# Preparing the first batch of an attention and mixture-of-experts kernel with a bank for every projection

### What is the reference?

```python
mod = (silu(c) @ wmod).reshape(4, 6, 1, 128)          # shift, scale and gate for both halves of the block
sa, ca, ga, sb, cb, gb = (mod[:, i] for i in range(6))
ga = (2 * (ga >= 0) - 1) * maximum(abs(ga), 0.25)      # gb likewise
h = layernorm(x) * (1 + ca) + sa
q = einsum(h, q_a, q_b); k = einsum(h, k_a, k_b)       # low rank, 16 heads of 8
v = h @ v_w.T + v_b
att = softmax(causal(q @ k.T / sqrt(8)))
x = x + ga * ((att @ v) @ o_w.T + o_b)
h = layernorm(x) * (1 + cb) + sb
x = x + gb * moe(h)                                    # 8 experts, 2 for each row, and a shared one
```

### What does the change do?

For batch 0 alone, the shared bank and its eight turns are given up. The transposed inputs of both halves go to banks 2 and 3, the q projections to 4 and 5, the k projections to 6 and 7, v again to 2 and 3. ScalarE's copies and the splits get separate buffers for each half (`start_qf`, `start_rest`, `start_parts`). The first loads are cut up and reordered (x in halves, the two modulation columns needed first, q's low-rank weights before k's). q is folded and projected, then k, then v; the other modulation columns and the gates come behind them. VectorE takes three of the four splits and then the modulation, gates and folded output weights. SP issues all four stores, then q's loads, then k's. Later batches keep their order; only counts of their waits are renumbered.

```diff
-TURN0 = len(PREP) + 1
+TURN0 = 1
...
+        start_qf = [qf, probs[:, 3840:4864].rearrange("p (a t) -> p a t", a=2)]
+        start_rest = [rest, probs[:, 4864:5888].rearrange("p (a t) -> p a t", a=2)]
+        start_parts = [parts, probs[:, 5888:7424].bitcast(BF16).rearrange("p (a b t) -> p a b t", a=2, b=3)]
...
+        def start_split(eng, c, side):
+            n = 2 * side + c
+            f, r, pt = start_qf[c], start_rest[c], start_parts[c]
+            eng.wait_ge(start_read, 2 + n + 1)
+            eng.tensor_tensor(r[:, side, :], f[:, side, :], pt[:, side, 0, :], ALU.subtract).then_inc(start_step[n], 1)
+            eng.wait_ge(start_step[n], 1)
+            eng.tensor_copy(pt[:, side, 1, :], r[:, side, :]).then_inc(start_step[n], 1)
+            eng.wait_ge(start_step[n], 2)
+            eng.tensor_tensor(pt[:, side, 2, :], r[:, side, :], pt[:, side, 1, :], ALU.subtract)\
+                .then_inc(start_step[n], 1)
...
         def _(sp):
-            sp.dma_start(x_sb[:, 0:TT, :], xt[:, 0:TT, :]).then_inc(x_first, 16)
+            sp.dma_start(cT_sb[:, :], cT).then_inc(mod_loaded, 16)
+            sp.dma_start(x_sb[:, 0:4, :], xt[:, 0:4, :]).then_inc(x_first[0], 16)
+            sp.dma_start(wm[:, 0:2 * D], wmod[:, 0:2 * D]).then_inc(mod_loaded, 16)
+            sp.dma_start(x_sb[:, 4:TT, :], xt[:, 4:TT, :]).then_inc(x_first[1], 16)
+            sp.dma_start(wv[:, :], vwT).then_inc(v_loaded, 16)
...
-            for c in range(2):
-                for side in range(2):
-                    store_parts(0, c, side)
             for side in range(2):
-                sp.wait_ge(parts_stored[side], 2 * PART_BYTES)
-            load_slot(0, 0)
+                for c in range(2):
+                    sp.wait_ge(start_step[2 * side + c], 3)
+                    dst = parts_dram[0:1, side, :, :, :, :].rearrange("b j g d (h t) -> (b g d h) j t", h=HG)
+                    sp.dma_start(dst[:, :, CH * c:CH * c + CH], start_parts[c][:, side, :, :])\
+                      .then_inc(parts_stored[side], 16)
+            sp.wait_ge(parts_stored[0], 2 * PART_BYTES)
+            load_slot(0, 0, (0,))
+            sp.wait_ge(parts_stored[1], 2 * PART_BYTES)
+            load_slot(0, 0, (1,))
             load_slot(0, 1)
...
         def _(act):
...
+            for side in range(2):
+                for c in range(2):
+                    act.wait_ge(start_filled, 2 + 2 * side + c + 1)
+                    bank, scale = ps[4 + 2 * side + c], (SCALE, 1.0)[side]
+                    act.activation(start_parts[c][:, side, 0, :], bank[:, :], ACT.Copy, scale=scale)
+                    act.activation(start_qf[c][:, side, :], bank[:, :], ACT.Copy, scale=scale).then_inc(start_read, 1)
...
         def _(pe):
...
+            def project(side, w):
+                pe.wait_ge(qk_copied, side + 1)
+                for c in range(2):
+                    pe.wait_ge(start_read, c + 1)
+                    mm(ps[4 + 2 * side + c][:, :], w[:, :], hT[:, c, :], start=True, stop=True).then_inc(start_filled, 1)
+
+            pe.wait_ge(consts_made, 4)
+            for c in range(2):
+                pe.wait_ge(norm_done, c + 1)
+                for n in range(4):
+                    m = tr(ps[2 + c][:, P * n:P * n + P], xn[:, c, n, :], ident[:, :])
+                m.then_inc(start_filled, 1)
+                if c == 0:
+                    pe.wait_ge(silu_done, 1)
+                    for j in range(2):
+                        m = mm(ps[1][:, B * j:B * j + B], wm[:, D * j:D * j + D], silu[:, 2, :], start=True, stop=True)
+                    m.then_inc(mod_filled, 1)
+            fold(0, qaT_sb, qbd)
+            project(0, wq)
+            fold(1, kaT_sb, kbd)
+            project(1, wk)
+            pe.wait_ge(v_loaded, 16)
+            for c in range(2):
+                for n in range(4):
+                    m = mm(ps[2 + c][:, P * n:P * n + P], hT[:, c, P * n:P * n + P], wv[:, :], start=True, stop=True)
+                m.then_inc(start_filled, 1)
+            pe.wait_ge(small_loaded, 16 * 4)
+            for j in range(2, 6):
+                m = mm(ps[1][:, B * j:B * j + B], wm[:, D * j:D * j + D], silu[:, 2, :], start=True, stop=True)
+            m.then_inc(mod_rest_filled, 1)
+            pe.wait_ge(silu_spread, 1)
+            pe.wait_ge(start_read, 6)
+            for bank, j in ((4, 2), (5, 5), (6, 3), (7, 4)):
+                for b in range(B):
+                    m = mm(ps[bank][:, D * b:D * b + D], siluB[:, b, :], wm[:, D * j:D * j + D],
+                           start=True, stop=True)
+            m.then_inc(gates_filled, 1)
...
             pe.wait_ge(o_folded, 1)
+            pe.wait_ge(start_read, 8)
             for s in first_rows():
...
             for side, w in enumerate((wq, wk)):
+                dve.wait_ge(qk_folded, side + 1)
                 dve.tensor_copy(w[:, :].rearrange("p (g d h) -> p g h d", g=NG, d=HD),
                                 ps[0][:, D * side:D * side + D].rearrange("p (g h d) -> p g h d", g=NG, h=HG))\
                     .then_inc(qk_copied, 1)
...
+                if side == 0:
+                    start_split(dve, 1, 0)
+            start_split(dve, 0, 1)
+            start_split(dve, 1, 1)
...
```

More of the change, by code:

```diff
@@ L483, in adaln_block @@
         waited_dve = sem("waited_dve")
-        x_first = sem("x_first")
+        x_first = [sem("x_first0"), sem("x_first1")]
+        mod_loaded = sem("mod_loaded")
+        v_loaded = sem("v_loaded")
+        start_filled = sem("start_filled")
+        start_read = sem("start_read")
+        start_step = [sem("start_split0"), sem("start_split1"), sem("start_split2"), sem("start_split3")]
         x_rest = sem("x_rest")
         small_loaded = sem("small_loaded")
-        lowrank_loaded = sem("lowrank_loaded")
+        lowrank_loaded = [sem("q_lowrank_loaded"), sem("k_lowrank_loaded")]
         lowrank_zeroed = sem("lowrank_zeroed")
@@ L496, in adaln_block @@
         qk_folded = sem("qk_folded")
+        silu_spread = sem("silu_spread")
+        mod_rest_filled = sem("mod_rest_filled")
         qk_copied = sem("qk_copied")
@@ L616, in split @@
             elif n == 1:
-                eng.wait_ge(split_step[side], 2 * (2 * b + c) + 1)
+                eng.wait_ge(split_step[side], 2 * (2 * (b - 1) + c) + 1)
                 eng.sem_inc(waited_pool if eng is nc.gpsimd else waited_dve, 1)
@@ L620, in split, with load_parts @@
             else:
-                eng.wait_ge(split_step[side], 2 * (2 * b + c) + 2)
+                eng.wait_ge(split_step[side], 2 * (2 * (b - 1) + c) + 2)
                 eng.tensor_tensor(parts[:, side, 2, :], rest[:, side, :], parts[:, side, 1, :], ALU.subtract)\
                     .then_inc(split_done[side], 1)
+        def start_split(eng, c, side):
[8 more added lines that the diff above has]
+                .then_inc(start_step[n], 1)
+        def load_parts(eng, b, q, sides):
+            for i in range(3):
+                at = slice(3 * HD * i, 3 * HD * (i + 1))
+                if 0 in sides:
+                    q_part = parts_dram[bass.ds(b, 1), 0, i, q, :, :].rearrange("b d f -> (b d) f")
+                    eng.dma_start(QS[at, HG * T * q:HG * T * (q + 1)], q_part.unsqueeze(1).broadcast_to([HD, 3, HG * T]))\
+                       .then_inc(slot_loaded[q], 16)
+                if 1 in sides:
+                    k_parts = parts_dram[bass.ds(b, 1), 1, :, q, :, :].rearrange("b j d f -> (b d) j f")
+                    eng.dma_start(KS[at, HG * T * q:HG * T * (q + 1)], k_parts).then_inc(slot_loaded[q], 16)
         def units(b, q):
@@ L639, in _ @@
                 sp.dma_start(KS[r:r + 1, :], ones16[:, :]).then_inc(ones_stored, 16)
-            sp.dma_start(cT_sb[:, :], cT).then_inc(small_loaded, 16)
-            sp.dma_start(wm[:, :], wmod).then_inc(small_loaded, 16)
-            sp.dma_start(wv[:, :], vwT).then_inc(small_loaded, 16)
+            sp.dma_start(wm[:, 2 * D:6 * D], wmod[:, 2 * D:6 * D]).then_inc(small_loaded, 16)
             sp.dma_start(wo[:, :], owT).then_inc(small_loaded, 16)
@@ L654, in store_parts, with load_slot @@
             def store_parts(b, c, side):
-                sp.wait_ge(split_done[side], 2 * b + c + 1)
+                sp.wait_ge(split_done[side], 2 * (b - 1) + c + 1)
                 dst = parts_dram[bass.ds(b, 1), side, :, :, :, :].rearrange("b j g d (h t) -> (b g d h) j t", h=HG)
                 sp.dma_start(dst[:, :, CH * c:CH * c + CH], parts[:, side, :, :]).then_inc(parts_stored[side], 16)
[L659 to L668, removed]
+            def load_slot(b, q, sides=(0, 1)):
+                load_parts(sp, b, q, sides)
             def prefill(b, n):
@@ L882, in dispatch_tile @@
                                                     rows[:, n - n0, r, :], None).then_inc(rows_sent, 16)
-            pool.wait_ge(x_first, 16)
             norm(0, 0)
             norm(0, 1)
[L887 to L890, removed]
+            start_split(pool, 0, 0)
```

(99 more changed lines are left out.)

### What does the profiler show before the change?

One profiled execution on the slowest core, in us unless ns is written; L12 is line 12 of the kernel. 1 busy time (PEld: TensorE's weight loads), 2 busy tenths in 40 slices (PEclk: granted clock), 3 DMA queues, 4 the chain that ended last, 5 costly groups with the idle time before them and its releaser, 6 DMA issues.

```text
span 882.5 us, 17879 instructions
## 1 busy us (share of the span) xinstructions
PE 801.2 (91%) x5450; PEld 470.5 (53%) x5450; DVE 558.4 (63%) x1251; ACT 479.6 (54%) x994; POOL 354.9 (40%) x488
## 2 busy tenths in 40 slices
PE   4739999999899999699999999988799999999985
PEld 4413345444344454244445445533487899999952
DVE  3169877777877887667878788785326044444427
ACT  0200567756766756467656666567535355555514
POOL 3200233322234344323523735424777445555530
PEclk9955799999999999699999999998999999999998
DMA  5152411453322453321354200013311212222228
GB/s 110 36 161 53 145 57 56 128 158 101 89 74 61 120 145 103 84 60 55 93 145 128 73 3 1 2 47 94 135 52 53 67 53 71 66 72 67 64 74 216
DMA packets 87409, 74.40 MB, mean 84 GB/s; under 512 B 10080, under 2 KB 81515, under 8 KB 84898
## 3 DMA queue, kind: packets, MB, share of 16 engines
q1 hardware_dynamic: 80386, 63.83, 26.2%
q0 software_dynamic: 4544, 8.47, 3.0%
q10 hardware_dynamic: 2400, 1.11, 0.7%
HBM read 36.88 MB, written 36.93 MB: 84 GB/s over the span
## 4 chain that ended last, share of the span: by engine, by line
PE 72%; ACT 6%; DMA 6%; DVE 5%; issue 5%; POOL 3%; SPq 2%; ACTq 1%; POOLq 0%; DVEq 0%
PE bank L1172 14%; PE bank L1281 14%; PE bank L1265 11%; PE bank L1391 8%; PE bank L1373 8%; ACT probs L1031 5%; PE bank L1176 3%; POOL routed_rows L880 3%; DMA QK<-qk_parts 2%; PE bank L1147 2%; PE bank L1319 2%; PE bank L1291 2%; PE bank L1329 1%; DMA probs<-in_kb 1%; PE bank L1365 1%
## 5 line engine op out<-in xcount | busy, mean ns | idle before, releaser
L1510 DVE TENSOR_REDUCE rowmax<-bank 128x1 f32<-128x512 f32 (+3 forms) x608 | 363.1, 656 | 112.0 <-PE bank L1176 67.8
L1031 ACT ACTIVATE probs<-bank 128x512 f32<-128x512 f32 (+1 forms) x608 | 300.9, 593 | 114.5 <-PE bank L1265 106.3
L1172 PE MATMUL bank<-QK 72*128 72x512 bf16 (+3 forms) x768 | 222.8, 350 | 20.4 <-DMA QK<-qk_parts 18.4
L1265 PE MATMUL bank<-QK 75*128 75x512 bf16 (+3 forms) x768 | 211.4, 338 | 17.7 <-ACT probs L1031 10.6
L1281 PE MATMUL bank<-probs,vg 128*32 128x512 f32 (+3 forms) x1536 | 149.3, 505 | 1.5 <-POOL probs L909 1.5
L1172 PEld LDWEIGHTS bank<-QK 72*128 72x128 bf16 x768 | 69.0, 101 | 134.8 <-DVE rowmax L1510 57.1
L909 POOL TENSOR_SCALAR_AFFINE_SELECT probs<-probs 128x512 f32<-128x512 f32 x128 | 82.0, 651 | 134.2 <-ACT probs L1031 124.3
L1265 PEld LDWEIGHTS bank<-QK 75*128 75x128 bf16 x768 | 72.4, 101 | 98.3 <-ACT probs L1031 61.0
L960 POOL DMA_INDIRECT routed_results<-QK x78 | 76.4, 979 | 79.2 <-DVE QK L1801 65.9
L1176 PE MATMUL bank<-maskb,identb 128*128 128x128 bf16 (+2 forms) x352 | 91.2, 259 | 0.0
L852 POOL TENSOR_SCALAR gparts<-gmax 128x32 bf16<-128x32 f32 x16 | 4.7, 293 | 191.3 <-DVE gmax L1517 191.3
(11 more groups left out here) (193 smaller groups left out, 790.4 us busy)
## 6 DMA issues: line engine op xcount, KB each, us to landing
routed_rows<-empty_row SPq DMA_DIRECT2D x48, 390.0 KB, 4.2
QK<-qk_parts SPq DMA_DIRECT2D x96, 192.0 KB
qk_parts<-parts SPq DMA_DIRECT2D x16, 384.0 KB, 2.7
QK<-routed_rows SPq DMA_DIRECT2D x39, 130.0 KB, 2.2
QK<-routed_results SPq DMA_DIRECT2D x16, 256.0 KB, 5.3
v_all<-in_down_w SPq DMA_DIRECT2D x8, 256.0 KB
probs<-in_up_w SPq DMA_DIRECT2D x1, 2048.0 KB
out<-QK SPq DMA_DIRECT2D x8, 256.0 KB, 2.3
```

The lines of the kernel that those rows point to most:

```text
L1031: act.activation(pr4[:, u % PR, h:h + pack(w), 0:w], exp_bank[XBANK[nx][0]][:, 0:w * pack(w)].rearrange("p (h t) -> p h t", h=pack(w)), AC ...
L1172: m = mm(bank[:, w * n:w * n + w], QS4[0:KA, q % NG, h0 + n, P * i:P * i + P], KS4[0:KA, q % NG, h0 + n, c0:c0 + w], start=n == 0 or not d ...
L1265: m = mm(exp_bank[bank][:, w * n:w * n + w], KS4[0:KB, q, h + n, P * j:P * j + P], QS4[0:KB, q, h + n, t0:t0 + w], start=True, stop=True)
L1510: dve.tensor_reduce(rowmax[:, q % 2, h0:h0 + nh, i, c0 // CH], row_bank[RBANK[NR * (q % NG) + f][0]][:, 0:w * nh].rearrange("p (h s) -> p ...
```

### What were the times without the change?

| | |
|---|---|
| median of 3 runs | 882.58 us (880.36 to 885.52) |
| profiled execution, its time | 884.71 us |
| its span in the profile | 882.5 us |
| TensorE busy (PE) | 801.2 us, 91% |
| VectorE busy (DVE) | 558.4 us, 63% |
| ScalarE busy (ACT) | 479.6 us, 54% |
| GpSimd busy (POOL) | 354.9 us, 40% |

### What happened to the run time?

Change in run time: -1.5%.

The kernel after took 872.49 us (median of 4 runs, 871.33 to 873.58) against 883.98 us for the kernel before beside it (880.36 to 885.52): a ratio of 0.985, with a 95% interval of 0.9809 to 0.989. In the first set the profiled execution took 871.89 us with a span of 870.0 us, 12.5 us less than before. Busy times hardly moved (TensorE 794.5 us, VectorE 560.1, ScalarE 479.6): work was not removed, it starts earlier.

What follows compares the result with a forecast made beforehand. The prediction took a serial start to bound the kernel: the first row would start near 45 instead of 60 us, 15 us less, a little lost to crowded queues, giving 868 us, range 861 to 874.

Steps and rivals of the forecast that it cites:

- The start bounds the kernel: Start of batch 0: the first score matmul waits until 60.18 us, and a shift of the first row shifts the end.
- The transposes start near 9.5 us: Start of TensorE's preparation: transposes begin near 9.5 us, ahead of the projections, v and gates.
- The last split: End of the preparation's splits, ahead of the stores and loads: put near 31 us.
- The loads land near 43: q loads issued behind all four stores, with ten microseconds from first load's issue to landing: about 43 us.
- the folded weights end at 43 to 49 and last: Folded output weights, hidden before at 53.03: end at 43 to 49 us, probably after the loads; first row near 45.
- 24 to 30 us of TensorE: Folding, transposes, modulation, projections, v and gates: 30 us slow, 24 with later ones faster; gates end at 35 to 41.
- VectorE's tail behind the gates: VectorE's work between the gates' end and the folded output weights: about 8 us more.
- reordering rather than removing work: Batch 0's preparation: TensorE no longer waits for each read before the next projection; work is reordered, hardly removed.
- The other side: Rival in the score rows: an earlier start keeps clock 0.50 through the next 30 us, adding about 25, to 893; slower 0.03.

### Why was the prediction right, and where it was not?

**The main cause.** The kernel became faster because the score rows of the first batch start 13.5 us earlier (46.67 in place of 60.18 us), and they do so mainly because TensorE no longer waits for ScalarE's read after each step of the preparation. With only these waits put back into the changed kernel, the first row came at 54.77 us, 8.1 us later, and side by side on one chip it took 881.39 us (0.9941 of the kernel before) where the changed kernel took 868.69 us (0.9783). Two smaller parts: the gate matmuls moved behind both halves, alone in the old kernel, brought the first row 2.66 us forward, with no change of the time beyond its interval; the first loads put back into their old order cost the changed kernel 3.2 us at the first row. These parts were measured in different surroundings, so that they come near to 13.5 in sum (14.0) is no proof that they add. VectorE's larger share of the splits and the earlier issue of q's loads were not taken back by themselves.

**The start bounds the kernel, and a shift of the first row shifts the end.** This was the prediction's premise, and it was right in the main. The first row moved by 13.5 us, the profiled span by 12.5, the medians by 11.5 in one set of runs and by 17.6 in another. On the way the distance wavers: the same store of row maxima came 13.2 us earlier in the first batch (110.94 against 124.09), 9.6 earlier in the third (384.14 against 393.72), and the first read of routed rows 12.5 earlier (686.02 against 698.56). With the waits of one bank put back, the two comparisons gave some 3 us (from two different sets of runs) and 12.7 us (side by side) at the end, for 8.1 and 8.75 us at the first row, so the share that arrives is not known closely.

**The transposes start near 9.5 us.** This step failed: they started at 12.81. It took x to be there as early as before, when the statistics of the whole of it began at 6.45. The first half's statistics did start at 5.99, but the second half landed only at 10.02, 7.8 us behind its issue, and VectorE normalizes only after both halves' statistics, so the later half counted. Why it took so long is not shown: the modulation columns ahead of it in the queue are not enough of a reason, as with the first loads back in their old order, where these columns come behind it, it took 7.7 us as well. The last split ended at 34.1 where 31 was predicted, and the first row came at 46.7 and not near 45.

**The loads land near 43, the folded weights end at 43 to 49 and last.** The order and the figures came out, 44.53 and 46.45, but with some luck. The loads were 3.1 us late at the split and made up half of it, with 10.4 us from the split to the landing where 12 were allowed. For the weights, a start at 9.5 with 24 to 30 us of TensorE ends at 33.5 to 39.5; the prediction put 35 to 41 there, 1.5 us more with no term for it, and 24 is reached only if all four projections are fast, not the later ones alone. From the first transposes to the end of the gates TensorE took 26.06 us: 21.64 of matmuls, less than the sum's 24, and 4.42 of pauses, for which the sum had no term. So a late start and unforeseen pauses were made up by shorter matmuls. The prediction took TensorE's matmuls slow or fast by two rows of the old trace, 2.07 us for a projection at 24 us and 1.1 later. In the changed kernel the first projections of q and of k took 2.09 us each, the second ones 1.70 and 1.44, and the gates 3.84 where they had taken 5.30 to 5.50. VectorE's tail behind the gates was 7.6 us (38.87 to 46.45) where about 8 was predicted. That the folded weights end last was tested: with VectorE's spread of the silu row taken out of their way, the wait between the loads' landing and the first row fell from 2.14 to 0.69 us.

**The separate banks, reordering rather than removing work.** The mechanism was named, that TensorE no longer waits for each read, but the prediction held reads, order and durations together in one sum. The runs took it apart: at least half of what the banks give is not the waits themselves. With only the waits put back into the changed kernel, TensorE took 35.82 in place of 26.06 us from the first transposes to the end of the gates, and 7.36 of these 9.76 us are longer matmuls (29.00 us busy in place of 21.64). Two other kernels with separate banks, one with the first loads in their old order and one with VectorE's copy of the silu row moved forward, were busy for 23.7 and 23.4 us there, in 25.5 and 24.9 us; against these the longer matmuls are 5.3 and 5.6 us of 10.3 and 11.0. That the waits bring longer matmuls is shown; by what means is not.

**The other side, a longer stretch at half clock, did not come.** The rival was that the rows would keep their granted clock of 0.50 for longer when they start earlier. They ran at 0.50 in both kernels, and it rose 41 to 42 us behind the first row in both (near 101 us before, near 88 after), so the low clock moved along with the rows.

**868 us in a range of 861 to 874.** The measured 872.49 us lies inside, 4.5 above the likeliest. The gain was 11.5 us in this set and 17.6 in the other, where 15 was forecast; that the forecast lies between the two rests in part on the luck told above.

### What carries over to other kernels?

Where a preparation goes through one PSUM bank in turns, count two costs: the wait for each read, and longer matmuls between the pauses; a free bank for each step saved 8 us at the first row here, and about half or more of the time that the waits added on TensorE was the second cost. When a chain of loads is shortened, look for what was hidden behind it (here the folded output weights) and price it, as it ends last next. An early load helps only as far as the engine that uses it does not stand, in its own order, behind something later.

### What did the runs show of the hardware?

The length of a TensorE matmul changed by almost two where the granted clock did not: a fp32 projection of 512 columns took 2.07 us at 24.19 us and 1.12 us at 39.36 us in the kernel before, in stretches that both show a granted clock of 1.00. What differed was the work ahead of it: in the second case 5.3 us of gate matmuls without a pause, in the first the folding and modulation, which ran without a pause too, from 12.75 to 22.3 us, and left the next projection slow. So these runs don't give a rule for when the matmuls get shorter. With the gates moved away, the second half's projection took 2.07 us again, and with the waits of one bank all of them did.

In the kernel after, the column does show one such change. TensorE stood idle from 25.0 to 27.2 us, the granted clock went to 0.50 (1.2 GHz) near 27.0, k's first projection then took 2.09 us, and the clock came back to 1.00 (2.4 GHz) near 30.4. So 2.07 to 2.09 us is what a projection takes at the lower level, and matmuls of that length at the start of the kernels stand under a recorded 1.00. The Trainium skill, TensorE: Matmul & The Clock Gate, Part 1: The HAM clock gate, says that the array is throttled by default and that activity releases it, from 1.2 to 2.4 GHz. The two lengths here agree with its two levels; that the folding and modulation left the next projection slow does not fit easily. That page of the Trainium skill also says that the clock events of a trace have been seen to be unreliable.

In the score rows the clock stayed low under load: after a pause of 7.8 us in the kernel after, they ran at a granted clock of 0.50 until about 88 us, though the profile has TensorE busy for 15.00 of 15 us in them. The durations agree with the column here: a score matmul of 512 columns took 617 ns on average from 60 to 80 us and 381 ns from 95 to 125 us. By that page of the Trainium skill, activity should have released the clock; here it did not for some 41 us, and the measurement decides. As VectorE was busy 14.96 of 15 us too, these runs can't say what it cost.

The landing of one and the same load varied by more than some of the effects: the second half of x (256 KB), issued at 2.25 us in the same order, landed at 10.02 and 9.65 us in two executions of the kernel after, at 8.36 and 9.38 in two with the waits of one bank, and at 8.81 in the one with the silu row's copy moved forward.
